# A graph layer's edge plan: one-hots made value by value with one-operand compares

## What was changed

The one-hots is_hi and the masks under_lo are laid out with the value outside and the edge column inside ([125, 32, 400] and [125, 33, 400] in place of [125, 400, 32] and [125, 400, 33]). Each value's plane of 125x400 is made by one tensor_scalar compare with a constant, 25 for the high digit and 31 for the low one, in place of eight tensor_tensor compares with broadcast operands; planes that are constant are set by memset ahead. All planes are made in one go where part 0 was made before. The counting matmuls read one column of each plane, so that their 32 and 33 elements lie 800 bytes apart. The counter table is gone.

```diff
-        is_hi = sb("is_hi", [EROWS, ECOLS, PLAN], BF16)
-        under_lo = sb("under_lo", [EROWS, ECOLS, PLAN + 1], BF16)
+        is_hi = sb("is_hi", [EROWS, PLAN, ECOLS], BF16)
+        under_lo = sb("under_lo", [EROWS, PLAN + 1, ECOLS], BF16)
...
-                pe.wait_ge(plan_onehots, 2 * c + 2)
+                pe.wait_ge(plan_onehots, 2)
+                pe.wait_ge(plan_edges, 3)
                 for e in range(c * ECOLS // PLAN_PARTS, (c + 1) * ECOLS // PLAN_PARTS):
-                    mm = pe.matmul(ps_under, is_hi[:, e, :], under_lo[:, e, :],
+                    mm = pe.matmul(ps_under, is_hi[:, :, e], under_lo[:, :, e],
                                    start=(e == 0), stop=(e == ECOLS - 1))
...
+            dve.memset(is_hi[:, HIGHS:PLAN, :], 0.0).then_inc(plan_edges, 1)
+            dve.memset(under_lo[:, 0, :], 0.0).then_inc(plan_edges, 1)
+            dve.memset(under_lo[:, PLAN, :], 1.0).then_inc(plan_edges, 1)
...
-            def plan_onehot(c):
-                n = ECOLS // PLAN_PARTS
-                e = slice(c * n, (c + 1) * n)
-                dve.tensor_tensor(is_hi[:, e, :], hi16[:, e].unsqueeze(2).to_broadcast([EROWS, n, PLAN]),
-                                  count_to[:, 0:PLAN].unsqueeze(1).to_broadcast([EROWS, n, PLAN]), ALU.is_equal)\
-                   .then_inc(plan_onehots, 1)
-                dve.tensor_tensor(under_lo[:, e, :], lo16[:, e].unsqueeze(2).to_broadcast([EROWS, n, PLAN + 1]),
-                                  count_to[:, :].unsqueeze(1).to_broadcast([EROWS, n, PLAN + 1]), ALU.is_lt)\
-                   .then_inc(plan_onehots, 1)
+            def plan_onehot():
+                for j in range(HIGHS):
+                    hot = dve.tensor_scalar(is_hi[:, j, :], hi16[:, :], float(j), None, ALU.is_equal)
+                hot.then_inc(plan_onehots, 1)
+                for j in range(1, PLAN):
+                    hot = dve.tensor_scalar(under_lo[:, j, :], lo16[:, :], float(j), None, ALU.is_lt)
+                hot.then_inc(plan_onehots, 1)
...
-            plan_onehot(0)
+            plan_onehot()
             dve.wait_ge(more_ids_in, 128)
             dve.tensor_copy(id_rows_f[0:ODD, :, :], id_rows[0:ODD, :, :]).then_inc(ids_moved, 1)
...
-            plan_onehot(1)
-            plan_onehot(2)
             dve.wait_ge(s_weights, 16 * NWEIGHTS)
             make_rec(0, 0)
-            plan_onehot(3)
             make_rec(0, 1)
```

More of the change, by code:

```diff
@@ L59, in gnn_resnorm @@
     PLAN_PARTS = 4
-    assert EROWS * ECOLS == E and N <= PLAN * PLAN * P and NPAIRS == EG and E + P <= EG * GROUP
+    HIGHS = (N - 1) // (PLAN * P) + 1
+    assert HIGHS < PLAN and EROWS * ECOLS == E and N <= PLAN * PLAN * P and NPAIRS == EG and E + P <= EG * GROUP
     starts = nc.dram_tensor("starts", [PLAN, PLAN], I32, kind="Internal").ap()
@@ L102, in gnn_resnorm @@
         lo16 = sb("lo16", [EROWS, ECOLS], BF16)
-        count_to = sb("count_to", [EROWS, PLAN + 1], BF16)
-        count_i = sb("count_i", [EROWS, PLAN + 1], I32)
-        is_hi = sb("is_hi", [EROWS, ECOLS, PLAN], BF16)
-        under_lo = sb("under_lo", [EROWS, ECOLS, PLAN + 1], BF16)
+        is_hi = sb("is_hi", [EROWS, PLAN, ECOLS], BF16)
+        under_lo = sb("under_lo", [EROWS, PLAN + 1, ECOLS], BF16)
         under = sb("under", [PLAN, PLAN + 1])
@@ L209, in gnn_resnorm @@
         plan_onehots = sem("plan_onehots")
+        plan_edges = sem("plan_edges")
         plan_counted = sem("plan_counted")
@@ L555, in _ @@
             pool.memset(xt[:, :, 0:D], 0.0).then_inc(s_const, 1)
-            pool.iota(count_i[:, :], pattern=[[1, PLAN + 1]], base=0, channel_multiplier=0).then_inc(plan_iota, 1)
             pool.iota(limit[:, :], pattern=[[GROUP, PLAN // BLOCKS], [0, BLOCKS]],
@@ L1126, in _ @@
             dve.memset(no_message[:, :, D:REC], -1.0).then_inc(pad_made, 1)
-            dve.wait_ge(plan_iota, 6)
-            dve.tensor_copy(count_to[:, :], count_i[:, :]).then_inc(plan_step, 1)
+            dve.wait_ge(plan_iota, 5)
+            dve.memset(is_hi[:, HIGHS:PLAN, :], 0.0).then_inc(plan_edges, 1)
+            dve.memset(under_lo[:, 0, :], 0.0).then_inc(plan_edges, 1)
+            dve.memset(under_lo[:, PLAN, :], 1.0).then_inc(plan_edges, 1)
             dve.tensor_copy(place[:, :], place_i[:, :]).then_inc(placed, 1)
@@ L1140, in _ @@
                .then_inc(plan_step, 1)
-            dve.wait_ge(plan_step, 7)
+            dve.wait_ge(plan_step, 6)
             dve.tensor_copy(hi16[:, :], blk_hi[:, :]).then_inc(plan_step, 1)
@@ L1144, in _ @@
             dve.tensor_reduce(faults[0:EROWS, 0:1], in_order[:, :], AX_X, ALU.max).then_inc(faults_made, 1)
-            dve.wait_ge(plan_step, 9)
-            def plan_onehot(c):
-                n = ECOLS // PLAN_PARTS
-                e = slice(c * n, (c + 1) * n)
-                dve.tensor_tensor(is_hi[:, e, :], hi16[:, e].unsqueeze(2).to_broadcast([EROWS, n, PLAN]),
-                                  count_to[:, 0:PLAN].unsqueeze(1).to_broadcast([EROWS, n, PLAN]), ALU.is_equal)\
-                   .then_inc(plan_onehots, 1)
-                dve.tensor_tensor(under_lo[:, e, :], lo16[:, e].unsqueeze(2).to_broadcast([EROWS, n, PLAN + 1]),
-                                  count_to[:, :].unsqueeze(1).to_broadcast([EROWS, n, PLAN + 1]), ALU.is_lt)\
-                   .then_inc(plan_onehots, 1)
+            dve.wait_ge(plan_step, 8)
+            def plan_onehot():
[5 more added lines that the diff above has]
+                hot.then_inc(plan_onehots, 1)
             def note_receivers(i, s):
@@ L1222, in _ @@
             dve.tensor_tensor(over[:, 1, :], ps_starts, limit[:, :], ALU.subtract).then_inc(plan_step, 1)
+            dve.wait_ge(plan_step, 10)
+            dve.tensor_reduce(worst[:, :], over[:, :, :], AX_X, ALU.max).then_inc(plan_step, 1)
             dve.wait_ge(plan_step, 11)
-            dve.tensor_reduce(worst[:, :], over[:, :, :], AX_X, ALU.max).then_inc(plan_step, 1)
-            dve.wait_ge(plan_step, 12)
             dve.tensor_scalar(worst_over[:, 0:1], worst[:, 0:1], float(BLOCK_EDGES), None, ALU.is_gt)\
@@ L1228, in _ @@
             dve.tensor_scalar(worst_over[:, 1:2], worst[:, 1:2], 0.0, None, ALU.is_gt).then_inc(plan_step, 1)
-            dve.wait_ge(plan_step, 14)
+            dve.wait_ge(plan_step, 13)
             dve.tensor_tensor(faults[0:PLAN, 1:2], worst_over[:, 0:1], worst_over[:, 1:2], ALU.max)\
```

## The computation

```python
edge_in = concatenate([edges, nodes[receivers], nodes[senders]], axis=-1)
h = relu(edge_in @ We1 + be1)
new_edges = h @ We2 + be2
agg = segment_sum(new_edges, receivers, num_segments=nodes.shape[0])
h2 = relu(concatenate([agg, nodes], axis=-1) @ Wn1 + bn1)
out = layernorm(nodes + h2 @ Wn2 + bn2)
```

## Where the time went without the edit

| | |
|---|---|
| median of 3 runs | 970.24 us (969.47 to 971.49) |
| the profiled execution: time / span | 971.17 us / 969.4 us |
| busy share: TensorE matmul / VectorE / GpSimd / ScalarE | 94% / 84% / 70% / 55% |
| chain that ended last: TensorE's share | 90% |
| mean granted TensorE clock | 0.974 of full speed |

### One profiled run, no edit

How to read it: one execution, slowest core, us unless ns; L and a number is a source line. 1 busy time by engine, 2 the same in 40 slices (tenths; PEclk the granted TensorE clock), 3 DMA queues, 4 the chain that set the end, 5 groups by cost and what they waited for, 6 DMA issues and landing times.

```text
span 969.4 us, 29218 instructions
## 1 busy us (share of the span) xinstructions
PE 906.8 (94%) x7372; PEld 750.2 (77%) x7372; DVE 811.2 (84%) x2882; ACT 534.8 (55%) x1081; POOL 679.4 (70%) x613
## 2 busy tenths in 40 slices
PE   0386999999999999999999999999999999999985
PEld 0375888888888888888888888888888888888864
DVE  7703798988988888889888989989889888898897
ACT  0012665665656656656656556656566566666543
POOL 7876677677777767777777777777777777777300
PEclk9766999999999999999999999999999999999998
DMA  3125576777777777777777777777777777777542
GB/s 72 24 50 147 141 175 178 175 175 181 176 179 177 175 179 175 179 179 171 178 177 178 177 170 185 174 179 175 178 176 175 180 177 178 179 171 181 136 123 69
DMA packets 306259, 155.70 MB, mean 161 GB/s; under 512 B 209033, under 2 KB 290437, under 8 KB 306233
## 3 DMA queue, kind: packets, MB, share of 16 engines
q1 hardware_dynamic: 175855, 84.19, 36.2%
q10 hardware_dynamic: 111306, 51.63, 18.6%
q0 software_dynamic: 19072, 19.57, 11.2%
HBM read 116.31 MB, written 38.95 MB: 160 GB/s over the span
## 4 chain that ended last, share of the span: by engine, by line
PE 90%; issue 3%; DVE 2%; DMA 1%; POOL 1%; ACT 1%; SPq 1%; ACTq 0%; DVEq 0%
PE ps_nh L762 17%; PE ps_new L770 17%; PE ps_node L803 9%; PE ps_node L756 9%; PE ps_msg L747 8%; PE ps_s L698 7%; PE ps_eh L715 4%; PE ps_eh L735 3%; PE ps_eh L729 3%; PE ps_er L686 2%; PE ps_er L707 2%; PE ps_msg L729 2%; PE ps_s L688 1%; PE ps_node L651 1%; PE ps_eh L716 1%
## 5 line engine op out<-in xcount | busy, mean ns | idle before, releaser
L587 POOL DMA_INDIRECT sender<-in_x,gather_ids x204 | 264.1, 1295 | 64.1 <-issue 51.6
L583 POOL DMA_INDIRECT edge_recv<-in_x,gather_ids x204 | 214.6, 1052 | 101.3 <-issue 48.5
L592 POOL DMA_INDIRECT edge_recv<-in_x,gather_ids x188 | 198.4, 1055 | 63.3 <-issue 63.0
L770 PEld LDWEIGHTS ps_new<-wn_sb,nhid 128*128 128x128 f32 x1568 | 197.4, 192 | 50.2 <-ACT nhid L972 27.4
L762 PE MATMUL ps_nh<-node_t,wn_sb 128*128 128x512 f32 x392 | 209.8, 619 | 0.0
L770 PE MATMUL ps_new<-wn_sb,nhid 128*128 128x64 f32 x1568 | 196.4, 269 | 1.5 <-ACT nhid L972 1.4
L966 ACT ACTIVATE node_t<-ps_node 128x512 f32<-128x512 f32 x196 | 117.0, 597 | 112.6 <-PE ps_node L803 110.2
L972 ACT ACTIVATE nhid<-ps_nh,bn_c 128x512 f32<-128x512 f32 x196 | 133.2, 682 | 72.7 <-PE ps_nh L762 72.7
L747 PEld LDWEIGHTS ps_msg<-we_sb,ehid 128*128 128x128 f32 x784 | 104.2, 194 | 50.4 <-issue 44.5
L803 PE MATMUL ps_node<-onehot,windows_hi 128*64 128x128 f32 x784 | 131.2, 244 | 0.0
L756 PE MATMUL ps_node<-ident,xt 128*128 128x128 f32 x784 | 121.6, 278 | 3.4 <-ACT node_t L966 3.4
(11 more groups left out here) (113 smaller groups left out, 1460.8 us busy)
## 6 DMA issues: line engine op xcount, KB each, us to landing
windows<-messages SPq DMA_DIRECT2D x784, 33.0 KB
xt<-in_x SPq DMA_DIRECT2D x97, 256.0 KB
out<-res ACTq DMA_DIRECT2D x97, 256.0 KB
xwin<-in_x SPq DMA_DIRECT2D x188, 96.0 KB
edge_recv<-in_edge_attr ACTq DMA_DIRECT2D x97, 128.0 KB
messages<-rec ACTq DMA_DIRECT2D x94, 132.0 KB
rel_b<-rels SPq DMA_DIRECT2D x47, 256.0 KB, 3.4
edge_recv<-in_x,gather_ids POOLq DMA_INDIRECT x392
```

What stands on the lines that cost most here:

```text
L583: pool.indirect_dma_start(out=edge_recv[:, s, u, D:2 * D], out_offset=None, in_=x, in_offset=bass.IndirectOffsetOnAxis(ap=gather_ids[:, s, ...
L587: pool.indirect_dma_start(out=sender[:, s, u * D:(u + 1) * D], out_offset=None, in_=x, in_offset=bass.IndirectOffsetOnAxis(ap=gather_ids[: ...
L592: pool.indirect_dma_start(out=edge_recv[:, s, u, D:2 * D], out_offset=None, in_=x, in_offset=bass.IndirectOffsetOnAxis(ap=gather_ids[:, s, ...
L770: mm = pe.matmul(ps_new[:, (w * U + u) * D:(w * U + u + 1) * D], nhid[:, w, u * P:(u + 1) * P], wn2_sb[:, :], start=True, stop=True)
```

## On the chip

New time over old: 1.0049, so close to no change.

The changed kernel takes 974.95 us (median of 6 runs, 973.72 to 975.75) against 970.09 us before in the same runs: a ratio of 1.0049, 95% interval 1.0036 to 1.0062. It is slower by half a per cent. The profiled execution has a span of 974.0 us, 4.6 us more than before.

What follows compares the result with a forecast made beforehand. The prediction took the loop's start to be bound by gathers held behind long compares, then by TensorE; freeing 15 to 17 us of queue would bring the plan's sum to 56 to 62 us, shifting everything 10 to 16 us: 959 us, range 951 to 970.

Steps and rivals of the forecast that it cites:

- a gain of 10 to 16 us: Whole kernel: everything behind the plan's sum was to shift earlier by 10 to 16 us; chance 0.83 of faster by over 0.2%.
- the short compares would free the gathers on GpSimd: GpSimd's gather queue before the loop: gathers wait only for short instructions; 15 to 17 of some 19 us lost come back.
- 56 compares would take 10 to 16 us: VectorE before the loop: one-operand compares at 0.17 to 0.28 us each, in place of eight taking 28 us together.
- the first edge group start at about 22 us: TensorE's first group: ids delayed 3 to 8 us by VectorE, but the group waits for gathers anyway; start about 22 us.
- TensorE would then be the limit: TensorE before the loop: becomes the next limit, with four groups and four counts, plan's sum at 56 to 62 us.
- four counts of 2.7 us: TensorE's counting matmuls between the first edge groups: 2.7 us per count, taken from the profile before the change.
- a doubling to cost 11 us: TensorE's counts reading columns 800 bytes apart: if doubled, they cost 11 us more, half of it hidden.
- a fourfold time as the way to slower: TensorE's counts: spread reads take four times as long, 32 us more, kernel ends near 985 us; chance of slower 0.11.
- the fourth group's gathers held up the plan's sum before: Kernel before, TensorE: the fourth group's gathers, landing at about 68 us, hold up the plan's sum at 71.94.

## Review

### Why the prediction was wrong

The forecast was 959 us, the measured time 974.95 us: slower than the 970.09 us before, where a gain of 10 to 16 us was forecast. The main cause is that the counting matmuls of the changed layout read their 32 and 33 elements 800 bytes apart. (These are the 400 matmuls of one-hots with masks, done in four counts of 100 between the first groups of 512 edges; the plan's sum, plan_sum, comes behind them, and the loop behind that.) One takes 64 ns in place of about 28, at either clock, and while TensorE works on them its clock falls to, or stays at, its 1.2 GHz level. The changed kernel with one thing altered, two columns kept side by side so that the reads lie 4 bytes apart, took 960.83 us, though a gather was held for 11.69 us there.

- **That the short compares would free the gathers on GpSimd: right, in part by luck.** Gathers that took 3.20 us beside a wide compare take 0.94 us in the changed kernel. With the old two-operand compares cut into five, and nothing else changed, a gather took about 1.2 us and the kernel 957.82 us, a gain of 13 us. The gain that was forecast is therefore there to be had, by the length of the old compares alone. But the reason given, that a gather waits for a short instruction and not for a long one, does not hold for every compare: one-operand compares of 0.17 to 0.9 us held a gather for 11.0 to 50.69 us in three other layouts. That those of the changed layout hold none, no row of before could show.
- **That 56 compares would take 10 to 16 us and the first edge group start at about 22 us: right**, at 11.5 and 22.58 us. Its reason was not: the group no longer waits for gathers but for its ids, which VectorE has ready 4 us later than before, behind the compares.
- **That TensorE would then be the limit, with four counts of 2.7 us: the first half was right; the price was the step that failed.** It was taken from the old layout's row. The four counts took 25.6 us in place of 10.8. The prediction did name the spread reads, with a doubling to cost 11 us, "half of it hidden", and a fourfold time as the way to slower, but its sum has nothing for them. The counts took 2.4 times as long, and nothing was hidden: with TensorE the limit, every microsecond moves the plan's sum. That sum was forecast at 56 to 62 us; with counts of 10.8 us in place of 25.6 the measured 75.50 us would be 60.7.
- **What was not named: the clock.** With the layout changed and the old wide compares kept, 200 counts that began right behind matmuls at the high level took 12.83 us, the granted clock fell from 1.00 to 0.50 within them, and the transposes after them took 1.12 us and not 0.66. With the clock brought up before the first edge group by extra matmuls, the first count took 6.50 us and left the clock low again, and the kernel still took 972.05 us. The edge groups between the counts thus ran in 8.6 us each, where they take 5.7 us at the high level. This did not break the forecast's sum: from the first group to the plan's sum it left 23 to 29 us beside the counts, and 27.3 us were measured. It is a gain that the changed kernel misses, not a term that the prediction had too low.
- **That the fourth group's gathers held up the plan's sum before: a misreading that did not enter the sum.** In the kernel before, TensorE works on its last count until 70.59 us, and the transposes of the fourth group start at once behind it; the gathers had held up only the first two groups, the second for 12.56 us.

The loss can be read off against a version with the same one-operand compares, two columns kept side by side (reads 4 bytes apart) and gaps between the compares. From its first edge group to the plan's sum TensorE takes 31.0 us (24.03 to 55.06); the changed kernel takes 52.9 us (22.58 to 75.50). Of the 21.9 us between them, 15.1 are counts (25.6 against 10.6) and 6.8 the edge groups and transposes at the lower clock. That version took 955.31 us, the changed kernel some 20 us more. The end of the kernel follows the plan's sum to within 1.5 us: sums at 55.06, 71.94 (before) and 75.50 us belong to profiled executions of 955.62, 971.17 and 975.75 us.

Four kernels with two-operand compares, which differ only in the layout and in the compares' length, show that the loss needs neither the one-operand compares nor their place. Old layout and long compares: 970.6 us (the kernel before). Old layout and cut ones: 957.8 us. New layout and long ones: 983.9 us. New layout and cut ones: 973.4 us, nearly the changed kernel's 974.95. The layout costs 13 to 16 us and the cut gives back 10 to 13; the change contained the layout and a cut of its own.

By distance, a counting matmul took about 28 ns at 2 and 4 bytes, 34 at 8, 63 at 16 and 64 at 800. The Trainium skill, on the page Advanced Engine Details and Errata, section SBUF Cachelines, says that SBUF has lines of 16 bytes, and that at least two hits on a line are needed to absorb its latency. The trace agrees: 8 bytes, two elements to a line, cost 34 ns, and from 16 bytes on, one to a line, the price is 63 to 64 ns and does not grow.

Open is why the clock falls. In the traces, all six rows of counts with reads 16 or 800 bytes apart that began at the high level ended at the low one, and the eight that began at the low level and had transposes right behind them stayed there. But close reads alone do not keep it up: of fourteen rows of counts with reads 2 to 8 bytes apart that began at the high level and had transposes right behind them, three ended at the low one, among them the last count of the kernel before (2.96 us, then transposes of 1.12 us). Open is also what lets one row of short compares hold a gather and another not.

### What to carry to other kernels

When a change moves data to suit the engine that writes it, price the engine that reads it too: here VectorE won 16 us of work, and TensorE, compared with reads 4 bytes apart, lost 15 us in reads and 7 us at a lower clock, on the path that had just become the limit. A layout between the two, two or four neighbours side by side, can serve both. And if a long VectorE instruction holds up gathers on GpSimd, cut it, or put gaps into a row of short ones, before changing anything else; the cut alone brought 13 us. That the instructions are short is not enough: look at the gathers' own rows.

### What the runs showed of the hardware that was not expected

- Short compares can hold a gather longer than long ones. Rows of one-operand compares without a gap held one gather for 11.0 us (runs of 4 columns, 0.17 us each), 11.69 us (runs of 2) and 50.69 us (single elements, 0.9 us each), until the last was done. The same compares over 400 columns or in runs of 8, at 0.205 us each, held none: 0.94 us. With a wait after every fourth compare, in runs of 2, seven of the eight gathers beside them took 1.4 to 2.1 us, one 0.95.
- The Trainium skill, on the page SBUF — State Buffer, section Who interferes with whom, says that a VectorE instruction in a two-port mode contends with GpSimd, and that whichever issues first has the shared ports for the whole instruction while the other is blocked. Here a gather was held over a row of 56 instructions and not over one; which of these compares ran in such a mode, no trace here shows.
- The granted clock read 1.00 from the start up to its first recorded fall (about 84 us in the changed kernel), while the ps_msg matmuls took 1.97 us, as they do at 0.50. The duration of a known matmul is the safer sign.
